# Dense attention and six window-attention layers on one core: look-back inputs by DMA, mask by ScalarE, row pairs for Wv Wo, earlier weight loads, one activation table set

**Profiler page.** One profiled execution on the slowest core, in us unless ns is written; L12 is line 12 of the kernel. 1 busy time (PEld: TensorE's weight loads), 2 busy tenths in 40 slices (PEclk: granted clock), 3 DMA queues, 4 the chain that ended last, 5 costly groups with the idle time before them and its releaser, 6 DMA issues.

```text
span 1965.2 us, 48899 instructions
## 1 busy us (share of the span) xinstructions
PE 1820.4 (93%) x20152; PEld 1032.1 (53%) x20152; DVE 1702.2 (87%) x1743; ACT 1548.5 (79%) x2588; POOL 1242.8 (63%) x915
## 2 busy tenths in 40 slices
PE   5899978589999999999999999999999999999986
PEld 1233323345656656565666555655665656555653
DVE  4888963799989999989999899998999989999964
ACT  0355655688988899889988898888988988899852
POOL 2111101677778777877787678777877778778731
PEclk7799988889999999999999999999999999999999
DMA  3111220000000000100000000000000010000000
GB/s 87 47 60 51 79 72 30 1 2 2 5 31 26 2 2 13 31 12 18 2 13 7 28 26 2 13 7 28 26 2 13 4 31 2 2 2 13 2 2 22
DMA packets 27140, 40.23 MB, mean 20 GB/s; under 512 B 4480, under 2 KB 19072, under 8 KB 26928
## 3 DMA queue, kind: packets, MB, share of 16 engines
q1 hardware_dynamic: 26928, 37.20, 6.1%
HBM read 32.80 MB, written 4.39 MB: 19 GB/s over the span
## 4 chain that ended last, share of the span: by engine, by line
PE 68%; ACT 13%; DVE 9%; DMA 4%; issue 4%; POOL 2%; SPq 1%; DVEq 0%; POOLq 0%; ACTq 0%
PE ps_o L1069 14%; PE ps_g L1014 12%; PE ps_g L1057 8%; PE ps_s L1045 5%; PE ps_g L1023 5%; PE ps_f L1103 4%; PE ps_g L1099 3%; PE ps_f L1109 3%; ACT qk L1207 3%; PE ps_o L361 3%; PE ps_s L344 2%; PE ps_g L339 2%; ACT Pl L1236 2%; PE ps_s L1039 2%; ACT qT L1229 2%
## 5 line engine op out<-in xcount | busy, mean ns | idle before, releaser
L1014 PE MATMUL ps_g<-wqk,xs 128*128 128x512 f32 x768 | 418.8, 630 | 46.3 <-ACT xs L1191 24.4
L900 POOL TENSOR_TENSOR rsin<-qk,scaled_tab 128x1024 f32<-128x1024 f32 x192 | 452.1, 2378 | 0.0
L1069 PE MATMUL ps_o<-zT,M 128*128 128x256 f32 x1536 | 349.3, 380 | 0.0
L1069 PEld LDWEIGHTS ps_o<-zT,M 128*128 128x128 f32 x1536 | 289.5, 190 | 71.7 <-issue 34.2
L1023 PEld LDWEIGHTS ps_g<-ident,rot 128*128 128x128 f32 x1536 | 195.0, 144 | 212.6 <-issue 156.8
L911 POOL TENSOR_TENSOR step<-guess 128x32 f32<-128x32 f32 x96 | 106.9, 1114 | 282.3 <-ACT guess L1216 282.3
L1207 ACT COPY qk<-ps_g 128x512 f32<-128x512 f32 x384 | 228.2, 595 | 72.2 <-PE ps_g L1014 61.4
L1241 ACT COPY zT<-ps_g 128x512 f32<-128x512 f32 x384 | 197.1, 600 | 68.8 <-PE ps_g L1057 67.6
L1023 PE MATMUL ps_g<-ident,rot 128*128 128x128 f32 x1536 | 235.9, 278 | 2.9 <-ACT xnT L1254 2.9
L1370 DVE TENSOR_TENSOR rcos<-qk,scaled_tab 128x2048 f32<-128x2048 f32 x96 | 223.7, 2330 | 10.2 <-DVE rot L1384 0.5
L1384 DVE TENSOR_TENSOR rot<-rcos,rn 128x2048 f32<-128x2048 f32 x96 | 230.5, 2401 | 0.0
(11 more groups left out here) (142 smaller groups left out, 3070.2 us busy)
## 6 DMA issues: line engine op xcount, KB each, us to landing
wqk<-in_wqk SPq DMA_DIRECT2D x24, 256.0 KB, 4.5
Q<-q_parts SPq DMA_DIRECT2D x48, 96.0 KB
K<-k_parts SPq DMA_DIRECT2D x48, 96.0 KB
wvT<-in_wvT SPq DMA_DIRECT2D x6, 512.0 KB, 3.3
wo<-in_wo SPq DMA_DIRECT2D x6, 512.0 KB, 4.3
scaled_tab<-in_tab SPq DMA_DIRECT2D x24, 128.0 KB, 2.1
w<-in_w SPq DMA_DIRECT2D x6, 341.0 KB, 3.1
q_parts<-part SPq DMA_DIRECT2D x4, 384.0 KB, 2.6
```

Source lines behind the costliest of these rows:

```text
L900: nc.gpsimd.tensor_tensor(r4[:, :, :, e, :], n4[:, :, :, 1 - e, :], sin[:, :, :, e, :].broadcast_to([128, 2, H, DH // 2]), ALU.mult).then_ ...
L1014: nc.tensor.matmul(bank_g("qk", T, j)[:], xs[:, it % 2, W + 128 * t:W + 128 * t + 128], wqk[:, S * j:S * j + S], start=True, stop=True).th ...
L1069: last = nc.tensor.matmul(ps_o[:, 0:256], M[(it // B) % 2][:, h, :], zT[:, h, 256 * half:256 * half + 256], start=h == 0, stop=h == H - 1)
```

**Starting point.**

| | before |
|---|---|
| median of 3 runs | 1964.11 us (1963.84 to 1977.39) |
| profiled execution, its time and its span | 1967.22 us, 1965.2 us |
| TensorE, matmuls busy | 1820.4 us (93%) |
| VectorE busy | 1702.2 us (87%) |
| ScalarE busy | 1548.5 us (79%) |
| GpSimd busy | 1242.8 us (63%) |
| mean granted TensorE clock | 0.963 |
| DMA | 40.23 MB |
| chain that ended last | PE 68%, ACT 13%, DVE 9%, DMA 4%, issue 4%, POOL 2%, SPq 1% |

**Reference program.**

```python
x = layernorm(x + dense_attention(x))
y = x
for i in range(6):
    y = attn_layer(shift_tokens(y), Wqkv[i], q_scale[i], k_scale[i], Wo[i]) + y
    y = ffn_layer(shift_tokens(y), ln_g[i], ln_b[i], W1[i], b1[i], W2[i], b2[i]) + y
return layernorm(x + y)

def attn_layer(x, Wqkv, qs, ks, Wo):          # 16 heads of 64
    q, k, v = split_heads(x @ Wqkv)
    q, k = l2norm(q) * qs, l2norm(k) * ks
    q = q * cos * scale + rotate_half(q) * sin * scale
    k = k * cos / scale + rotate_half(k) * sin / scale
    # windows of 32 queries see their own 32 keys and the 32 before (look-back),
    # masked to j <= i <= j + 32; softmax(8 * q k^T) v
    return local_attention(q, k, v) @ Wo

def ffn_layer(x, g, bln, W1, b1, W2, b2):     # 128 -> 2 * 341 -> 128
    a, gate = split(layernorm(x, g, bln) @ W1 + b1)
    return a * gelu(gate) @ W2 + b2
```

**Change tried.**

- The look-back half of `xw` is no longer made by a transpose and a copy out of PSUM: two DMA within SBUF move the rows of this tile and of the tile before into place. ScalarE copies 128 columns a tile, not 256.
- The mask, so far the first two matmuls (identity times mask, bf16) of each tile's scores, is written into the score banks by two ScalarE copies in the slot before; the score matmuls add to it.
- The 16 matmuls of a pair of pieces of Wv Wo alternate between rows 0 to 63 and rows 64 to 127 and between two banks; they stand in every second sequence's last slot, two banks at a time.
- The first layer's weights and tables are loaded at the beginning (before, during the last dense sequence), ahead of the first store of the parts; the second sequence's projections are done before the dense loop. The loads of later layers are issued in an order by slots.
- ScalarE keeps the set that holds Ln and Exp, and loads it again after each set of gates.

```diff
+LN_EXP = "natural_log_exp_and_others"
...
-            def stack(b, g):
-
+            def stack_q(b, g):
                 h = slice(4 * g, 4 * g + 4)
                 if g == 0:
-                    for k in range(2):
-                        sp.wait_ge(s_scr[k], 16 * (b + 1))
+                    sp.wait_ge(s_scr[0], 16 * (b + 1))
                 if not (isinstance(b, int) and b == 0):
                     sp.wait_ge(s_scored, G * (b - 1) + g + 1)
                 for pa in range(3):
                     src = q_parts[bass.ds(b, 1), pa, :, h, :].rearrange("o d h s -> o d (h s)").broadcast_to([3, HD, 4 * S])
                     sp.dma_start(Q9[24 * pa:24 * pa + 24, h, :], src).then_inc(s_stack[g], 16)
-                    src = k_parts[bass.ds(b, 1), :, :, h, :].rearrange("o b d h s -> (o b d) (h s)")
+
+            def stack_k(b, g):
+                h = slice(4 * g, 4 * g + 4)
+                if g == 0:
+                    sp.wait_ge(s_scr[1], 16 * (b + 1))
+                if not (isinstance(b, int) and b == 0):
+                    sp.wait_ge(s_scored, G * (b - 1) + g + 1)
+                src = k_parts[bass.ds(b, 1), :, :, h, :].rearrange("o b d h s -> (o b d) (h s)")
+                for pa in range(3):
                     sp.dma_start(K9[24 * pa:24 * pa + 24, h, :], src).then_inc(s_stack[g], 16)
+
+            def stack(b, g):
+                stack_q(b, g)
+                stack_k(b, g)
...
+            sp.wait_ge(a_full, 1)
+            load_x(1, x_b, s_x)
+            local.load_first()
             store_parts(0, 0)
+            sp.wait_ge(s_const, 4)
+            stack_q(0, 0)
             store_parts(0, 1)
-            sp.wait_ge(s_const, 4)
-            stack(0, 0)
+            stack_k(0, 0)
 
             def body(b, old, cur, new):
                 for g in range(G):
-                    if g == 0 and new:
+                    if g == 0 and new and old:
                         sp.wait_ge(s_part, 2 * (b + 1))
                         load_x(b + 1, x_b, s_x)
...
-                    if isinstance(b, int) and (b, g) == (B - 1, 0):
-                        local.load_first()
...
             project_v()
+            project_x(1)
+            copied = project_latents()
+            for k in range(2):
+                for n in range(3):
+                    project_q_or_k(k, n, copied)
...
-                        if new:
+                        if new and old:
                             if (g, j) == (0, 0):
                                 project_x(b + 1)
                             if (g, j) == (0, 2):
                                 copied = project_latents()
                             if g < 2 and j >= 5:
                                 project_q_or_k(g, j - 5, copied)
+                        if new:
                             if (g, j) == (3, 7):
                                 project_v()
...
             take_latents()
+            take_x()
+            take_latents()
...
             take_v(0)
+            for k in range(2):
+                for n in range(3):
+                    rotate(1, k, n)
...
-    return (it // B + 1, it % B) if t == 3 and 0 <= it < NIT and it // B + 1 < DEPTH else None
+    return (it // B + 1, it % B // 2) if t == 3 and 0 <= it < NIT and it % 2 and it // B + 1 < DEPTH else None
...
-                    sp.wait_ge(ld["tab"], 16 * t)
...
+            def earlier_inputs(T):
+                sp.wait_ge(g_free, gi["x", T] + 1)
+                if T == 0:
+                    sp.wait_ge(s_init, 4)
+                if T >= 2:
+                    sp.wait_ge(g_full, gi["z", T - 2, 3] + 1)
+                sp.dma_start(xw[W:128, T % 2, 0, :], xw[0:128 - W, T % 2, 1, :]).then_inc(xw_moved[T % 2], 16)
+                if T:
+                    sp.dma_start(xw[0:W, T % 2, 0, :], xw[128 - W:128, (T - 1) % 2, 1, :]).then_inc(xw_moved[T % 2], 16)
+                else:
+                    sp.dma_start(xw[0:W, 0, 0, :], xw[0:W, 0, 1, :]).then_inc(xw_moved[T % 2], 16)
+
             load_early(1)
-            for layer in range(1, DEPTH):
-                last = layer * B - 1
-                for t in range(3):
+            for T in range(NTILE):
+                layer = (T + AHEAD) // (NT * B) + 1
+                if (T + AHEAD) % (NT * B) == NT * B - 1 and layer < DEPTH:
+                    for j in range(4):
+                        load_qk_weights(layer, j)
+                earlier_inputs(T)
+                layer, t = (T + 3) // (NT * B) + 1, (T + 3) % (NT * B) - NT * (B - 1)
+                if t >= 0 and layer < DEPTH:
                     load_table(layer, t)
-                for j in range(4):
-                    load_qk_weights(layer, j)
-                load_table(layer, 3)
-                if layer + 1 < DEPTH:
+                layer = T // (NT * B) + 1
+                if T % (NT * B) == NT * B - 1 and layer + 1 < DEPTH:
                     load_early(layer + 1)
-                sp.wait_ge(f_free, fi["out", last] + 1)
-                for n in ("cols", "w1", "w2"):
-                    load(layer, n)
+                layer = (T - 7) // (NT * B) + 1
+                if T > 7 and (T - 7) % (NT * B) == NT * B - 1 and layer < DEPTH:
+                    sp.wait_ge(f_free, fi["out", layer * B - 1] + 1)
+                    for n in ("cols", "w1", "w2"):
+                        load(layer, n)
...
+                nc.gpsimd.memset(xw[:], 0.0).then_inc(s_init, 1)
...
-            def value_weights(layer, chunk):
-
-                if chunk == 0:
+            def value_weights(layer, part):
+
+                if part == 0:
                     pe.wait_ge(ld["wvT"], 16 * (layer + 1))
                     pe.wait_ge(ld["wo"], 16 * (layer + 1))
-                ps = bank_g("m", layer, chunk)
-                rows = slice(64 * (chunk // 2), 64 * (chunk // 2) + 64)
+                ps = [bank_g("m", layer, part, e) for e in range(2)]
                 for i in range(4):
-                    j = 4 * (chunk % 2) + i
-                    last = nc.tensor.matmul(ps[:, 128 * i:128 * i + 128], wvT[rows, j, :], wo[rows, j, :], start=True, stop=True)
-                last.then_inc(g_full, 1)
+                    j = 4 * part + i
+                    for e in range(2):
+                        rows = slice(64 * e, 64 * e + 64)
+                        last = nc.tensor.matmul(ps[e][:, 128 * i:128 * i + 128], wvT[rows, j, :], wo[rows, j, :], start=True, stop=True)
+                        if i == 3:
+                            last.then_inc(g_full, 1)
...
-                nc.tensor.transpose(ps[:, 0:128], xs[:, it % 2, 128 * t:128 * t + 128], ident[:])
-                nc.tensor.transpose(ps[:, 128:256], xs[:, it % 2, W + 128 * t:W + 128 * t + 128], ident[:]).then_inc(g_full, 1)
+                nc.tensor.transpose(ps[:, 0:128], xs[:, it % 2, W + 128 * t:W + 128 * t + 128], ident[:]).then_inc(g_full, 1)
...
             def scores(T):
                 it, t = tile_at(T)
                 pe.wait_ge(g_free, gi["qkT", T, 3] + 1)
-                if T:
-                    pe.wait_ge(sub_done, T)
-                for e in range(2):
-                    nc.tensor.matmul(ps_s[:, e], ident_b[:], mask[:, 0 if t == 0 else 1, :, :], start=True, stop=False, skip_group_check=True)
+                if T == 0:
+                    for e in range(2):
+                        nc.tensor.matmul(ps_s[:, e], ident_b[:], mask[:, 0, :, :], start=True, stop=False, skip_group_check=True)
+                else:
+                    pe.wait_ge(seeded, T)
...
+                pe.wait_ge(xw_moved[T % 2], 32 * (T // 2 + 1))
...
-            def take_value_weights(layer, chunk):
-                nc.scalar.copy(M[layer % 2][:, 4 * chunk:4 * chunk + 4, :],
-                               full_g("m", layer, chunk)[:].rearrange("p (h n) -> p h n", h=4)).then_inc(g_free, 1)
+            def take_value_weights(layer, part):
+                for e in range(2):
+                    nc.scalar.copy(M[layer % 2][:, 8 * e + 4 * part:8 * e + 4 * part + 4, :],
+                                   full_g("m", layer, part, e)[:].rearrange("p (h n) -> p h n", h=4)).then_inc(g_free, 1)
...
             def take_x(T):
-                nc.scalar.copy(xw[:, T % 2], full_g("x", T)[:, 0:256].rearrange("p (k d) -> p k d", k=2)).then_inc(g_free, 1)
+                if T:
+                    act.wait_ge(xw_moved[(T - 1) % 2], 32 * ((T - 1) // 2 + 1))
+                nc.scalar.copy(xw[:, T % 2, 1, :], full_g("x", T)[:, 0:128]).then_inc(g_free, 1)
+
+            def seed_scores(T):
+                act.wait_ge(sub_done, T)
+                src = mask[:, 0 if T % NT == 0 else 1]
+                for e in range(2):
+                    last = nc.scalar.copy(ps_s[:, e], src)
+                last.then_inc(seeded, 1)
...
+                if is_tile(T) and is_tile(T + 1):
+                    seed_scores(T + 1)
                 if gates is not None:
                     for k in range(3):
                         gate(gates, k)
```

(17 more changed lines are left out.)

**Outcome.** The edit saved 3.6% of the run time.

The changed kernel takes 1897.16 us (median of 4 runs, 1895.4 to 1897.48); beside it the kernel before took 1965.9 us. The ratio is 0.9637, 95% interval [0.9598, 0.9675]: about 69 us faster.

The account below looks back on a forecast made before the run. TensorE was taken to bound the tile stage, with VectorE limiting the gain. 65 us there plus 18 us in the dense stage gave 1964 - 83 = 1881 us, 8 times in 10 between 1845 and 1918.

Parts of the forecast that it names:

- the reason given for the discount (VectorE): Tile stage: VectorE, at 93% of the stage, can give up at most about 7%, so 65 of 87 us were counted.
- the two terms of the sum: Whole kernel: 65 us gained in the tile stage and 18 us in the dense stage, taken off 1964 us.
- 87 us leave TensorE's path in the tile stage, 65 of them count: Tile stage: mask 52 us, transposes 11, row halves of Wv Wo 11, wqk wait nearly all of 13.6; 65 us counted.
- 0.54 us a tile, counted 96 times: Tile stage: the two mask matmuls take 0.54 us on a slot's chain; with 96 tiles, 52 us off TensorE.
- ScalarE ends with less work, and its pieces on the chain shrink a little: ScalarE: mask copies add 115 us, fewer table loads free some 210 us; its short chain pieces shrink a little.
- Nearly all of the wait for wqk goes: Layer changes: TensorE waited 13.6 us for wqk; loads issued before the wait after the last rotation remove nearly all.
- 11 us by the row pairs, 11 by the transposes: Tile stage: side-by-side row halves of Wv Wo halve 22 us, saving 11; input transposes of 0.11 us save 11.
- 18 us more in the dense stage, as an estimate: Dense stage: second batch's projections fill the first stack's wait, and 3 MB of weights leave the last batch; 18 us.
- the prediction's way to the slower side: Weights queued ahead of first stores cost 20 us, or seeding or move's DMA 0.8 us a tile; near 1990; slower: 0.02.
- Its other half: Tile stage: seeding on ScalarE or the move's DMA lands on each slot's chain, costing 0.8 us a tile.

**Why the prediction was right, and where its terms were not.**

The forecast was 1881 us; the kernel takes 1897.16, against 1965.9 before. Below, a slot is the time from the maxima over one tile's scores to those of the next; a sequence has four, and slot times are medians over the 20 sequences from tile 8 to tile 88, the first slot beginning at a sequence's first tile. A turn is the dense stage's work on one sequence. The direction, the order of size and the reason given for the discount (VectorE) held, but the two terms of the sum were off in opposite ways: 65 us forecast for the tile stage came as 37.3, and 18 for the dense stage as 34.4. That 83 came so near the 69 measured is partly luck.

**Main cause.** Two things in about equal parts. First, ahead of the first tile the changed kernel gains 34.4 us between the two profiled executions, 20.0 of it shown by one run: with the second sequence's projections put back into the first turn and the weight loads back into the last, the kernel took 1915.55 us, and the two turns grew by 11.4 and 11.0 us. Second, the tile stage gains 37.3 us. In the 20 sequences 18.8 come from the mask's leaving TensorE and the table loads' leaving ScalarE together, and 14.6 are there with both of these taken back, about the 15.0 that the five layer changes lost before, with TensorE waiting for wqk. The slots ahead of the 20 sequences give 3.2, those behind them 0.7.

**"87 us leave TensorE's path in the tile stage, 65 of them count."** TensorE was indeed spared (1820.4 to 1743.9 us busy), but the stage gained only 37.3. The step that failed is the use of an average: VectorE's 93% of the stage was read as 7% of room everywhere. Slot by slot the room was uneven. In two of the four slots of each sequence VectorE was already busy for 15.70 of 15.87 and 15.16 of 15.53 us; these two did not move, and what TensorE was spared there is worth nothing. VectorE's idle time was 0.17 and 0.37 us in these two, before and after; in the other two it fell from 1.72 to 1.17 and from 1.18 to 0.52. There the whole of the mask counts: with the mask alone put back on TensorE, they grew by 0.53 us each, from 16.04 to 16.57 and from 15.44 to 15.97, and the other two by nothing. So 0.54 us a tile, counted 96 times, counted about 48 times.

**The proof from both sides.** With about 165 us of matmuls left out (every second head of the products with M) the kernel was only 16.9 us faster, at 1880.28, and only the first slot shortened. With about 1.1 us a tile left out of VectorE's sum of squares it was 30.4 us faster, at 1866.72, all of it in the two slots that TensorE could not move; the other two grew by 0.17 and 0.63 us. So after the change VectorE sets the length of two slots, and in the others the two engines are close: VectorE waits 0.87 us for the scores in the first and 0.21 us for a feed-forward product in the third.

**"ScalarE ends with less work, and its pieces on the chain shrink a little."** Right in the count: 216 table loads became 49. (The Trainium skill, "ScalarE: Activation LUTs", section "Table sets: the hidden batching unit", says that Ln followed by Exp needs one load, since one set holds both; the trace agrees for the kernel that loads this set itself, with no load at these two functions after, but the kernel before, which began with Exp's set, made 192 loads of 1.283 us there, two a tile.) What was missed is that this is the condition for the mask's gain. With the two loads a tile put back and the mask on ScalarE, ScalarE was busy 192.11 of 200 us, and 20 sequences took 1275.5 us; with the mask also back on TensorE 1282.3; with one set and the mask on TensorE 1279.3; with the whole change 1263.5. Alone the parts are worth 6.8 and 3.0 us, together 18.8.

**"Nearly all of the wait for wqk goes."** It went: before, the five sequences in which a layer changes took 66.6 to 67.8 us beside 64.1, 15.0 us in sum; with the new order of loads, and mask and table loads as before, none took over 64.7. The order of the loads alone was not put back.

**"11 us by the row pairs, 11 by the transposes."** The matmuls do run side by side (16 in the time of 8, 1.16 us), but the pieces stand in the fourth slot, where VectorE sets the pace. With mask and table loads as before, the four slots were 16.69, 15.86, 15.99 and 15.53 us against 16.58, 15.86, 16.09 and 15.53 in the kernel before. The third slot gained 0.10, about the transpose that left it, and the first lost as much: no sum is left for row pairs and look-back.

**"18 us more in the dense stage, as an estimate."** It was 34.4 to the first tile. 20.0 of it is shown by putting the two parts back: the first tile then came at 365.2 us, not 345.2. The last turn's share begins with the order of the issues. SyncE's own timeline in the kernel before (start, length, what):

```profile
239.11 0.37 SPq L838 DMA_DIRECT2D mask_f<-in_mask  x1
...
240.94 8.78 SPq L824 DMA_DIRECT2D scaled_tab<-in_tab  x4
249.76 1.86 SPq L815 DMA_DIRECT2D wqk<-in_wqk  x4
...
253.08 0.73 SPq L214 DMA_DIRECT2D Q<-q_parts  x1
```

These issues take 14 us, 8.78 of them for four table loads that wait for one another. The next stack of Q and K goes out behind them, 11.3 us after the maxima of its turn's second group began (241.8); after the change it is 1.0 us (227.39 after 226.4). TensorE stood still for 10.9 us in one piece, and the next group began 23.4 us after the one before, now 12.7. The granted clock was then at 0.5 of full speed from 258.2 to 271.9 us, and this next group took 16.2 us, not 12.7. With the loads put back into the last turn but not the waits between the table loads, the issues took 7.6 us, TensorE stood still for 5.5, and the turn was still 11.0 us longer: 5.5 in the group with the standstill and 5.1 in the next one, with the clock at 0.5 from 250.7 to 264.4. So the standstill cost more than its own length, through the clock behind it: 3.5 us more in the kernel before, 5.1 here.

At the start the same issues are over before the first parts are ready to be stored, so that the hold-up of the stores, the prediction's way to the slower side, did not come: the store goes out at 18.48 us, against 18.93 before. Its other half, that the seeding of the scores or the move's DMA would cost 0.8 us a tile, did not come either: no slot got longer by more than 0.02 us.

**What stays open.** Of the 34.4 us ahead of the first tile, 14.4 remain between the kernel before and the one with the two parts put back. 5.0 of them lie ahead of the first dense maximum, but kernels with the same first 30 us started it anywhere from 32.8 to 38.4 us, so that this is not put down to the change. 4.5 lie in the dense turns, 3.4 of these in the last, where the waits between the table loads are gone too, and 4.9 between the last dense maximum and the first tile; neither was tried alone. In other profiled executions with the whole change in the dense stage the first tile came at 346.2 to 350.7 us, and once, with the two table loads a tile put back, at 366.4, against 345.2 in the one compared here; so some of the 14.4 may be chance.

Six of the 20 sequences after take 0.4 to 1.3 us more than the usual 62.9; with the mask on TensorE none does. The clock goes with most of it: four of the six hold 3.4 us at 0.5 of full speed, with the mask on TensorE there is no such stretch in the 20 sequences, and with half of the products with M left out there are 22. With the mask on ScalarE and the two table loads put back there is none either, so that TensorE's lighter work alone is not the reason. That stays open, and so do the other two sequences.

**What to carry to other kernels.**

Where a pipeline repeats in a cycle of slots, read the busy times slot by slot before pricing a change: an engine at 93% of the stage can be at 98 to 99% in half of the slots, and then work taken from another engine counts only in the other half. Work that is moved to an engine needs room there first, so that moving it and making that room must be priced together. A queue of DMA issues that runs in program order is a resource of its own: loads with waits between them belong where the issuing engine has nothing else to do, not ahead of a transfer that the bound engine needs. And a standstill of TensorE can cost more than its own length: here the granted clock was low behind it.

**What the runs showed that was not expected.**

The first dense turn got 7.1 us shorter (59.5 to 52.4) although TensorE's granted clock in it fell, from 0.73 to 0.59 of full speed: between 1.2 and 2.4 GHz, it spent most of that turn at the lower level. TensorE had stood still for 3.48 us just ahead of it, waiting for K. In the first two groups of heads the lower clock cost next to nothing, because VectorE was busy for 20.15 of their 20.30 us; in the third, TensorE was busy throughout, and the group took 12.9 us, against 11.0 before at a clock of 0.79. The changed kernel, these two groups and then the third:

```profile
34.00:54.30 20.30, 19.08 (x37) 3.65 (x35) 20.15 (x37) 0.56 (x1) 2.88 (x4) 0.50 0.28 85
54.30:67.20 12.90, 12.90 (x32) 4.10 (x31) 11.47 (x22) 8.86 (x16) 0.00 (x0) 0.50 0.20 64
```

So the 7.1 us understate what moving the projections was worth: at nearly the same clock (0.58), with the two parts put back, the turn took 63.8 us, 11.4 more.
